# The half-width slots of a top-2 expert layer moved from slots 8 to 20 to slots 2 to 14, and the first gathers put into slots 17 to 19

**Trace summary.** One profiled execution on the slowest core, in us unless ns is written; L12 is line 12 of the kernel. 1 busy time (PEld: TensorE's weight loads), 2 busy tenths in 40 slices (PEclk: granted clock), 3 DMA queues, 4 the chain that ended last, 5 costly groups with the idle time before them and its releaser, 6 DMA issues.

```text
span 661.5 us, 11544 instructions
## 1 busy us (share of the span) xinstructions
PE 603.3 (91%) x3326; PEld 450.6 (68%) x3326; DVE 538.8 (81%) x1404; ACT 405.9 (61%) x779; POOL 348.9 (53%) x413
## 2 busy tenths in 40 slices
PE   8987897878888999899886999999999999999997
PEld 8654565546656888787765666776777767677873
DVE  4787899999966766666783969899999999989973
ACT  3684687774467998889755263656638366574520
POOL 6134867878776557888677380824818174000000
PEclk9987789997787999999998999999999999999999
DMA  8999600401343555566229243535535364444551
GB/s 223 295 383 386 161 29 30 128 29 49 93 133 105 165 162 165 157 189 178 73 73 227 60 128 102 161 112 136 139 102 162 106 150 123 120 112 114 147 160 32
DMA packets 79885, 92.57 MB, mean 140 GB/s; under 512 B 15361, under 2 KB 45803, under 8 KB 79822
## 3 DMA queue, kind: packets, MB, share of 16 engines
q1 hardware_dynamic: 74696, 83.32, 43.8%
q0 software_dynamic: 4288, 8.40, 4.2%
q10 hardware_dynamic: 838, 0.11, 0.1%
HBM read 63.56 MB, written 28.18 MB: 139 GB/s over the span
## 4 chain that ended last, share of the span: by engine, by line
PE 58%; DVE 18%; issue 6%; ACT 4%; another core or an unknown queue 1%; DMA 1%; POOL 1%; DVEq 0%; SPq 0%; ACTq 0%
PE bank L1811 9%; PE bank L1813 9%; PE bank L1812 8%; PE pair_banks L2105 7%; PE pair_banks L1713 4%; PE score_banks L1811 4%; PE score_banks L1813 4%; PE score_banks L1812 4%; PE pair_banks L1811 2%; PE pair_banks L1813 2%; PE pair_banks L1812 2%; DVE smax L1420 2%; DVE ssum L1412 1%; DVE xsb L1406 1%; PE pair_banks L1898 1%
## 5 line engine op out<-in xcount | busy, mean ns | idle before, releaser
L1020 ACT ACTIVATE r_s<-bank 128x512 f32<-128x512 f32 x136 | 80.6, 595 | 68.5 <-PE bank L1813 64.6
L1612 DVE TENSOR_TENSOR t_s<-rc_s,bcb 128x512 f32<-128x512 f32 x128 | 89.6, 702 | 4.8 <-PE pair_banks L2105 4.8
L646 POOL DMA_INDIRECT x_sorted<-xsb,posi x64 | 64.9, 1014 | 30.2 <-DVE xsb L1406 16.5
L733 POOL DMA_INDIRECT yg<-y_sorted,posi x64 | 70.7, 1105 | 18.4 <-issue 17.9
L1599 DVE TENSOR_TENSOR rc_s<-r_s,score_banks 128x512 f32<-128x512 f32 x90 | 61.1, 679 | 21.3 <-ACT r_s L1020 19.3
L1811 PE MATMUL bank<-fxh,Gh 128*128 128x512 f32 x136 | 73.7, 542 | 0.0
L785 ACT ACTIVATE t_h<-t_s 128x512 fp32r<-128x512 f32 x72 | 45.3, 629 | 41.6 <-DVE t_s L1612 26.0
L2105 PE MATMUL pair_banks<-t_s,Dn 128*128 128x512 f32 x128 | 63.3, 592 | 0.2 <-DVE t_s L1607 0.2
L1678 DVE TENSOR_TENSOR t_l<-t_s,t_h 128x512 fp32r<-128x512 f32 x72 | 54.8, 761 | 0.2
L1813 PE MATMUL bank<-fxh,Gl 128*128 128x512 f32 x136 | 53.9, 396 | 0.0
L1812 PE MATMUL bank<-fxl,Gh 128*128 128x512 f32 x136 | 53.6, 394 | 0.0
(11 more groups left out here) (384 smaller groups left out, 1808.5 us busy)
## 6 DMA issues: line engine op xcount, KB each, us to landing
bcb<-c_rows SPq DMA_DIRECT2D x128, 256.0 KB
wraw<-in_L_xattn_W SPq DMA_DIRECT2D x46, 256.0 KB
x_sorted<-wraw SPq DMA_DIRECT2D x1, 7936.0 KB, 24.5
y_sorted<-wraw SPq DMA_DIRECT2D x1, 7936.0 KB, 44.6
xg<-x_sorted SPq DMA_DIRECT2D x16, 256.0 KB
y_sorted<-ysb SPq DMA_DIRECT2D x16, 256.0 KB
ctxb<-in_ctx SPq DMA_DIRECT2D x8, 256.0 KB, 6.1
out<-x_all SPq DMA_DIRECT2D x8, 256.0 KB
```

The source lines that it names most:

```text
L646: pool.indirect_dma_start(out=xs, out_offset=bass.IndirectOffsetOnAxis(ap=posi[:, m, c:c + 1], axis=0), in_=xsb[:, m % SC, :], in_offset=N ...
L733: pool.indirect_dma_start(out=yg[:, j % 2, t, c, :], out_offset=None, in_=ys, in_offset=bass.IndirectOffsetOnAxis(ap=posi[:, j * TPS + t, ...
L1020: act.activation(r_s[:, n % RB2, :], bank[n % 3][:, :], ACT.Silu).then_inc(F["act"], 1)
L1612: tt(t_s[:, n % TB2, :], rc_s[:, n % CB2, :], bcb[:, p - 1, :], ALU.mult).then_inc(F["t"], 1)
```

**Timings so far.**

- time, median of 3: 660.66 us (659.06 to 663.37)
- profiled execution, its own time: 663.26 us
- its span in the profile: 661.5 us, mean granted clock 0.963
- TensorE busy: 603.3 us (91%)
- VectorE busy: 538.8 us (81%)
- ScalarE busy: 405.9 us (61%)
- GpSimd busy: 348.9 us (53%)
- expert part, first to last down product: 203.2 to 335.5 us

**Reference program.**

```python
logits = jnp.einsum('bsd,de->bse', context, Wg) + bg         # 8 experts
scores_topk, idx_topk = jax.lax.top_k(logits, 2)
weights = jax.nn.softmax(scores_topk, axis=-1)
# each chosen expert e (W1[e]: 128 x 512, W2[e]: 512 x 128) is applied to the normalised token,
# and the two results are added to the residual with their weights
```

**Modification.** The half slots start at slot 2 in place of 8, so they are slots 2, 4, ... 14 in place of 8, 10, ... 20. The first supertile's four gathers go out in slots 17, 18, 18 and 19 in place of 12, 14, 16 and 18, and VectorE adds them in at products (18, 1), (18, 3), (19, 1) and (19, 3). Ahead of the first gather GpSimd waits until slots 0 to 14 are stored; the wait for a count that is computed on the chip now stands ahead of the second supertile's gathers, after the last slot's weights. The small pieces of that computation on VectorE go to later slots, and its formulas are fitted to the new places.

```diff
-FIRST_AT = dict(gather=(12, 14, 16, 18), cmb=((13, 1), (15, 1), (17, 1), (19, 1)), rstd=20, pxn=(20, 1), ...
+FIRST_AT = dict(gather=17, cmb=((18, 1), (18, 3), (19, 1), (19, 3)), rstd=20, pxn=(20, 1), ...
-FULLS, HALF_FROM = 16, 8
+FULLS, HALF_FROM = 16, 2
...
-            def first_stored():
-                pool.wait_ge(s_eb, 2)
-                counts = [pool.value_load(needed[0:1, k:k + 1], ...) for k in range(2)]
-                for k in range(2):
-                    pool.wait_ge(s_y[k], counts[k])
-                    pool.tensor_tensor(turn[:, k:k + 1], mhalf[:, 0:1], mhalf[:, 0:1], ALU.mult)
...
             def gather(j, t):
                 if t == 0 and j == 0:
-                    first_stored()
+                    stored(HALF_TO)
...
             for b in range(2, NBK):
                 w_high(b, 0)
                 w1_low(b)
-                if b in FIRST_AT["gather"]:
-                    gather(0, FIRST_AT["gather"].index(b))
+                if 0 <= b - FIRST_AT["gather"] < 2:
+                    gather(0, b - FIRST_AT["gather"])
+                if b == FIRST_AT["gather"] + 2:
+                    gather(0, 3)
                 w_high(b, 1)
                 w2_low(b)
+                if b == FIRST_AT["gather"] + 1:
+                    gather(0, 2)
                 if b == FIRST_AT["rstd"]:
                     rstd(0)
+            pool.wait_ge(s_eb, 2)
+            first_stores = [pool.value_load(needed[0:1, k:k + 1], ...) for k in range(2)]
+            for k in range(2):
+                pool.wait_ge(s_y[k], first_stores[k])
+                pool.tensor_tensor(turn[:, k:k + 1], mhalf[:, 0:1], mhalf[:, 0:1], ALU.mult)
             for t in range(TPS):
                 gather(1, t)
...
-                ch.done(dve.scalar_tensor_tensor(f_at[:, :], is_half[:, :], -1000.0, f_at[:, :], ALU.mult, ALU.add))
...                                                   # (the same operation, now four lines later in plan_slots)
+                dve.scalar_tensor_tensor(f_at[:, :], is_half[:, :], -1000.0, f_at[:, :], ALU.mult, ALU.add)
...
-                ts(shifted[:, :, :], ahead(f_order), 2.0, 1.0 - HALF_FROM, ALU.mult, ALU.add)
+                ts(shifted[:, :, :], ahead(f_order), 2.0, -1.0, ALU.mult, ALU.add)
...
-                for at, piece in (((2, 1), needed_ranks), ((4, 1), needed_pieces), ((6, 1), needed_slots)):
+                for at, piece in (((9, 1), needed_ranks), ((11, 1), needed_pieces), ((13, 1), needed_slots)):
```

More of the change, by code:

```diff
@@ L54 @@
 FIRST_W = {20: (0, 0), 21: (0, 1), 22: (1, 0), 23: (1, 1)}
-FIRST_AT = dict(gather=(12, 14, 16, 18), cmb=((13, 1), (15, 1), (17, 1), (19, 1)), rstd=20, pxn=(20, 1), pxT_ps=(21, 0), pxT=(21, 0),
+FIRST_AT = dict(gather=17, cmb=((18, 1), (18, 3), (19, 1), (19, 3)), rstd=20, pxn=(20, 1), pxT_ps=(21, 0), pxT=(21, 0),
                 lg=(22, 0), lgS=(22, 1), back=(22, 2), sc=(23, 0), rt_a=(23, 0))
 HALF = ST // 2
-FULLS, HALF_FROM = 16, 8
+FULLS, HALF_FROM = 16, 2
 SPARE = FULLS // 2
@@ L715, in stored @@
                 pool.wait_ge(s_y[1], 16 * (count // 2))
-            def first_stored():
-                pool.wait_ge(s_eb, 2)
-                counts = [pool.value_load(needed[0:1, k:k + 1], min_val=16 * (E1 // 2), max_val=16 * ((NBK + 1 - k) // 2))
-                          for k in range(2)]
-                for k in range(2):
-                    pool.wait_ge(s_y[k], counts[k])
-                    pool.tensor_tensor(turn[:, k:k + 1], mhalf[:, 0:1], mhalf[:, 0:1], ALU.mult)
             def gather(j, t):
                 if t == 0 and j == 0:
-                    first_stored()
+                    stored(HALF_TO)
                 if t == 0 and j == 2:
@@ L759, in _ @@
                 w1_low(b)
-                if b in FIRST_AT["gather"]:
-                    gather(0, FIRST_AT["gather"].index(b))
+                if 0 <= b - FIRST_AT["gather"] < 2:
+                    gather(0, b - FIRST_AT["gather"])
+                if b == FIRST_AT["gather"] + 2:
+                    gather(0, 3)
                 w_high(b, 1)
                 w2_low(b)
+                if b == FIRST_AT["gather"] + 1:
+                    gather(0, 2)
                 if b == FIRST_AT["rstd"]:
                     rstd(0)
+            pool.wait_ge(s_eb, 2)
+            first_stores = [pool.value_load(needed[0:1, k:k + 1], min_val=16 * (E1 // 2), max_val=16 * ((NBK + 1 - k) // 2))
+                            for k in range(2)]
+            for k in range(2):
+                pool.wait_ge(s_y[k], first_stores[k])
+                pool.tensor_tensor(turn[:, k:k + 1], mhalf[:, 0:1], mhalf[:, 0:1], ALU.mult)
             for t in range(TPS):
```

**Forecast.** TensorE was taken to set the pace in the expert stage. 660.7 - 2.0 - 1.0 + 3.0 + 0.5 + 1.5 = 662.7 us, put at 662.0 since the estimates of TensorE's stand were upper ones; range 657 to 667.

**Effect.** Slower: a run takes 2.2% more time than it did.

| | before | changed |
|---|---|---|
| time, median (lowest to highest) of 10 runs | 661.22 us (658.51 to 665.88) | 677.56 us (672.40 to 680.45) |
| ratio, 95% interval | | 1.0224 (1.0187 to 1.0261) |
| profiled execution, its own time | 663.26 us | 671.79 us |
| its span, mean granted clock | 661.5 us, 0.963 | 670.0 us, 0.969 |
| TensorE / VectorE / GpSimd busy | 603.3 / 538.8 / 348.9 us | 599.8 / 537.7 / 348.2 us |

The account below looks back on a forecast made before the run.

Parts of the forecast that it names:

- The new waits for stores are met long before: GpSimd ahead of the first gather: the added waits for stored slots were taken as met, with no time in the sum.
- Slot 2's half piece awaits the last scatter, a stand of 3 us and 0.5 for the clock: Slot 2's load waits for every scatter; rows there at about 210.5, TensorE wants them near 207: 3.0 plus 0.5 us lost.
- the term for the clock: At slot 2's stand, where the clock is still 0.66: a delayed rise may cost another 0.5 us.
- Gathers crowded into slots 17 to 19, 1.5 us: GpSimd in three full slots: 10.8 us of gathers meet 7.1 us idle; about 1.5 us lost in late weights and normalisation.
- 2.0 us back because the pairs carry no gathers any more: Four pairs with a first gather each take 43.58 us against 41.56 plain; that 2.0 us goes away.
- 1.0 us back because the first supertile's normalisation meets a full slot in place of a half one: GpSimd idle 3.72 us ahead of 325.74, normalisation in a half slot; in a full one an estimated 1 us is hidden.

**Why the prediction was wrong.**

The forecast was no change that counts: 662.0 us, 657 to 667. Measured were 677.56 us against 661.22 us. A pair below is a half and a full slot; a plain slot or pair has no work of the first supertile in it. The main cause is a wait that the prediction dismissed. Before its first gather GpSimd now awaits the stores of slots 0 to 14, and stands for 8.32 us; the weight splits of the next slots are behind the gather in GpSimd's order, so TensorE stands for 6.17 us and goes on at a granted clock of 0.60 over the next 4 us, where it was 1.00 ahead of the stop. Slots 15 to 18 took 34.17 us, against 25.36 for four plain full slots. With that wait taken away (stores issued ahead of loads, one store less awaited; slot 2's early wait was removed in the same run by giving it other rows, and so another result), and the gathers just as crowded, they took 26.21 us: by these two traces the wait is worth 8.0 us. With one store less awaited and that store alone issued earlier, GpSimd did not wait ahead of the gather and the kernel took 668.78 us (ratio 1.0098, 1.0067 to 1.0129). Put alone into the kernel before (its first gather made to await the store three slots back), a wait of 5.99 us made that kernel 1.0% slower (1.0103, 1.0046 to 1.0161), with nothing else moved.

- **"The new waits for stores are met long before": the step that failed.** No row was read for it. Slot 14 is through at 283.71 us, and GpSimd, which works ahead, is ready for the gather at 287.65 us (295.97 less 8.32). Between them lie the way out to ScalarE (rows ready at 288.11), SyncE's program order (the store is issued at 293.26, behind the loads of slot 19) and the landing (295.97). Of the 8.3 us, 5.1 are SyncE's lag. It grows in the stretch of alternating half and full slots: the pair takes 10.38 us on TensorE, 5.2 per slot, and SyncE took 5.51 us per turn (mean of the twelve from slot 2 to slot 14) while it waited for next to nothing. The changed kernel enters that stretch at slot 2 with a lag of 2.8 us, the one before at slot 8 with 1.9, after it had kept to 0.7 at slot 2 with full slots of 6.34 us. With slot 2's early wait taken away the lag grew all the same, to 5.9 us at slot 14.
- **Slot 2's half piece awaits the last scatter, a stand of 3 us and 0.5 for the clock: the mechanism was right, the stand came out by luck, the term for the clock was low.** The time from the last scatter to the end of slot 0 grew from 5.79 to 10.43 us, 4.6 us. With slot 2's rows taken from a place that is filled early (a kernel with another result), it fell to 4.62 us and the kernel took 670.29 us (ratio 1.0147, 1.0084 to 1.0209); of the 5.8 us gained there its trace gave 2.2 back later. TensorE stood for 3.18 us, but two misses cancel in that: the rows were there 3.6 us after the end of the last scatter (200.73 to 204.32) and not 5.1, and TensorE stood from 0.4 us after it (201.14) and not from 1.6. The other 1.5 us go with the clock: in the 4 us behind the stand it was 0.50, the lower of the two levels, 1.2 and 2.4 GHz, and over the whole stretch 0.67 against 0.79. The size varies from one execution to the next: in three further traces with the same wait at slot 2 the time from the last scatter to the end of slot 0 was 10.39, 9.28 and 7.79 us, the last with a stand of 2.06 us and a granted clock of 1.00 behind it. Behind the other stop, at the first gather, the passes ran at the lower level again. The Trainium skill, "TensorE: Matmul & The Clock Gate", in the part "Wait — 56ns, not 53.3ns?", gives 426.7 ns from start to start of 512 columns at half clock and 215.7 at full. The trace agrees at half clock, with 0.42 us behind the stop, and is a little slower at full, with 0.23 us ahead of it; here the measured spacing counts.
- **Gathers crowded into slots 17 to 19, 1.5 us: too high, 0.85 us.** Four slots with all gathers and no wait took 26.21 us against 25.36.
- **2.0 us back because the pairs carry no gathers any more: held.** Four pairs without a gather took 41.54 us (220.11 to 261.65), against 43.58 us before with one each.
- **1.0 us back because the first supertile's normalisation meets a full slot in place of a half one: not there.** Slots 19 and 20 took 13.44 us before, as full and half, 3.05 over a plain pair of 10.39, and 15.64 us changed, as two full ones, 2.96 over 12.68.
- **Not seen: about 1.3 us in slots 11 to 14**, which took 22.06 us against 20.77 for two plain pairs. There the small operations of VectorE now lie that compute the count of stores to await (seven of them in 1.8 us at 271.28 us), where they lay in full slots 2, 4 and 6 before, and TensorE did not wait. Now it waited twice for `xl`, the low part of the next half slot's rows, which VectorE makes right behind them: 0.80 us at 262.36 and 1.13 us at 273.44, in place of one wait of 0.46 us, for another tile, in plain pairs. That is about 1.0 of the 1.3 us. No run put the operations elsewhere.

The terms as measured (slot 2, the gather's wait, crowding, slots 11 to 14, the pairs without gathers, the normalisation), 4.6 + 8.0 + 0.85 + 1.3 - 2.0 - 0.1 = 12.7 us, meet the 12.4 us by which the two traces differ from the last scatter to the end of slot 20. The ratio of 1.0224 is 14.8 us. The 2.4 us between them are open; they are as much as the interval's half width (0.0037 of 661 us), and the profiled execution of the changed kernel (671.79 us) was faster than all of its ten timed ones. Those go with the granted clock of the whole execution, from 672.40 us at 0.969, which is also that of the profiled one, to 680.45 us at 0.948; where the clock was lost in the slower ones no trace shows. Removing the two waits did not bring the kernel back to its time before: with both gone it took 665.96 us, ratio 1.0080. The order of stores ahead of loads that helped to remove one of them made weights late, by 3.8 us up to slot 14, and the 1.3 us of slots 11 to 14 stayed.

**What to carry to other kernels.**

A wait that moves in the program has to be priced by its whole chain, from the result on its last engine through the queue that issues the store to the landing, and against the time at which the waiting engine comes to it, not at which the consumer does: an engine that works ahead loses its lead. Look at how far the issuing queue lags behind what it is to store; a queue that needs as long per turn as the slot takes did not catch up here, and turning its order moved the wait to what was then last. And where two executions are compared, count from an event that both share, as a random shift of the part ahead (4.6 us here) can hide a stop of the same size.

**What the runs showed of the hardware.**

SyncE was at its limit from its own instructions alone, while it moved no data itself: from 206 to 295 us it waited for 0.3 us in all, and still its stores lagged more and more behind the rows. Its turn of four register loads, semaphore waits that were already met and five DMA issues took 5.5 us (issues of stores at 287.74 and 293.26), of which the issues themselves are 1.9 us (0.34 + 0.33 + 0.38 + 0.50 + 0.36). From the end of the rows' load (290.18) to the next issue (291.02) pass 0.84 us with one register load between, from 292.50, the end of the issue of the `bcur` load, to 293.26 another 0.76, again with one. How the rest of the turn divides no run shows. The Trainium skill, "DMA: Bandwidth & Descriptors", in "Latency and other measured facts", gives a floor of about 600 ns for a `tensor_load`. If that is the register load used here, which no run shows, the two gaps of 0.84 and 0.76 us agree with it: they lie above it and hold waits as well.
